# One-core fp32 adapter kernel: dummy matmuls in the first stage, another order of the x loads and of one store, last chunks in parts, new tables

### What is the reference?

```python
# B, L, DIM, BN, H = 4, 1024, 512, 128, 128; everything is fp32; h = cond_256, (4, 128)
dWd = ((h @ Wdd.T + bdd) * 0.1).reshape(B, BN, DIM)     # Wdd: (65536, 128), 33.5 MB
dWu = ((h @ Wdu.T + bdu) * 0.1).reshape(B, DIM, BN)     # Wdu: (65536, 128), 33.5 MB
down = relu(einsum('bld,bnd->bln', x, Wd + dWd) + bd)
up = einsum('bln,bdn->bld', down, Wu + dWu) + bu
return x + up                                           # x: (4, 1024, 512), 8.4 MB
```

### What was edited?

Wdd's last turn is written out. In it, x's piece 0 is loaded ahead of Wdd's last chunk, which comes in two halves; x units 0 and 1 are turned before the last two Wdd chunks are summed. Every turn but the first has one or two dummy matmuls (128x512, into a bank that is not in use) behind most of its chunks. The store of batch 0's first half of columns (1 MB) goes ahead of Wdu's chunk 14. Chunk 14 comes in two halves, chunk 15 in a half and two quarters, each turned by DVE as it lands. The tables of x units, down products and up units are new: 4 x units and 2 down products ahead of Wdu's steps instead of 2 and 1, and 20 up units that pass through ACT and POOL instead of 21. 19 units lie ahead of the last sum, as before.

```diff
-UNITS += [(b, i, 2, 0, HALF) for b in range(EARLY, B) for i in range(0, I, 2)][:-2]
-UNITS += [(b, i, 4, 2 * QD, QD) for b in range(EARLY) for i in range(0, I, 4)]
-UNITS += [(2, 0, 4, 2 * QD, QD), (2, 4, 2, 2 * QD, QD), (2, 6, 2, 2 * QD, QD)]
+UNITS += [(2, i, 2, 0, HALF) for i in range(0, I, 2)]
+UNITS += [(3, i, 2, 0, HALF) for i in range(0, 4, 2)]
+UNITS += [(b, i, 4, 2 * QD, QD) for b in range(B - 1) for i in range(0, I, 4)]
 UNITS += [(0, 0, 2, 3 * QD, QD), (0, 2, 2, 3 * QD, QD), (0, 4, 4, 3 * QD, QD)]
 UNITS += [(b, i, 4, 3 * QD, QD) for b in range(1, B - 1) for i in range(0, I, 4)]
-UNITS += [(B - 1, i, 2, HALF, HALF) for i in range(0, I - 4, 2)]
-UNITS += [(B - 1, i, 2, c, HALF) for i in range(I - 4, I, 2) for c in (0, HALF)]
+UNITS += [(3, i, 2, HALF, HALF) for i in range(0, 4, 2)]
+UNITS += [(B - 1, i, 2, c, HALF) for i in range(4, I, 2) for c in (0, HALF)]
 UP_UNITS = len(UNITS)
 BANK_COLS = 2 * HALF
-POOL_UNITS = 21
+POOL_UNITS = 20
...
-TURN_AT = {0: 2, 1: 3, 2: 4, 3: 5, 4: 6, 5: 7, 8: 8, 9: 9, 10: 10, 11: 11, 12: 12, 13: 13}
-DOWN_AT = {0: 1, 1: 2, 2: 3, 3: 4, 4: 5, 5: 6, 6: 7, 9: 8, 10: 9, 11: 10, 12: 11, 13: 12, 15: 13}
-LAST_DOWNS = (DOWN_UNITS - 2, DOWN_UNITS - 1)
-assert list(TURN_AT.values()) == list(range(2, LAST_DOWNS[0]))
-assert list(DOWN_AT.values()) == list(range(1, LAST_DOWNS[0]))
-UP_COUNT = {8: 1, 9: 1, 14: 2, 16: 1, 17: 1, 18: 2, 19: 1, 20: 2, 21: 1, 22: 1, 23: 1, 24: 1, 25: 1, 26: 1, 27: 1, 28: 1}
+EARLY_TURNS, EARLY_DOWNS = 4, 2
+TURN_AT = {0: 4, 1: 5, 3: 6, 4: 7, 5: 8, 7: 9, 9: 10, 11: 11, 15: 12, 18: 13}
+DOWN_AT = {0: 2, 1: 3, 3: 4, 4: 5, 5: 6, 6: 7, 7: 8, 8: 9, 10: 10, 12: 11, 15: 12, 19: 13}
+LATE = (DOWN_UNITS - 2, DOWN_UNITS - 1)
+assert list(TURN_AT.values()) == list(range(EARLY_TURNS, LATE[0]))
+assert list(DOWN_AT.values()) == list(range(EARLY_DOWNS, LATE[0]))
+UP_COUNT = {9: 1, 11: 1, 13: 1, 14: 1, 16: 2, 17: 1, 18: 1, 20: 1, 21: 2, 22: 1, 23: 2, 24: 1, 25: 1, 26: 1,
+            27: 1, 28: 1}
...
+UP_BEFORE_DOWN = {LATE[0]: POOL_UNITS + 7, LATE[1]: POOL_UNITS + 9}
+assert UP_BEFORE_LAST == POOL_UNITS - 1
...
-X_LOAD_AT = {0: 0, 2: 1, 4: 2, 6: 3, 10: 4, 12: 5, 14: 6}
-
-
-
-STORES = [(b, slice(0, I), slice(0, HALF)) for b in range(B - 1)] + [(B - 1, slice(0, 4), slice(0, HALF))]
+X_LOAD_AT = {0: 1, 2: 2, 4: 3, 6: 4, 8: 5, 12: 6}
...
+def is_first(it):
+
+    return isinstance(it, int) and it == 0
...
+            def load_halves(chunk, slot, summed, half_sem):
+                sp.wait_ge(chunk_summed, summed)
+                half = K * H // 2
+                sp.dma_start(w[:, slot, 0:half], chunk[:, 0:half]).then_inc(w_loaded[slot], 16)
+                sp.dma_start(w[:, slot, half:K * H], chunk[:, half:K * H]).then_inc(half_sem, 16)
+
+            def load_last(chunk, slot, summed):
+                sp.wait_ge(chunk_summed, summed)
+                for n, (k0, k1) in enumerate(LAST_K):
+                    sp.dma_start(w[:, slot, k0 * H:k1 * H], chunk[:, k0 * H:k1 * H]
+                                 ).then_inc(last_loaded[n] if n else w_loaded[slot], 16)
+
             def load_x(h):
                 b, i = X_PIECES[h]
                 sp.dma_start(xs[:, b, i], x_rows[b, :, i]).then_inc(x_loaded[h], 16)
...
             def turn(it):
                 for u in range(TURN_CHUNKS):
                     c = TURN_CHUNKS * it + u
+                    if isinstance(it, int) and c == CHUNKS - 1:
+                        load_x(0)
+                        load_halves(wdd_chunks[c], u, c - RING_D + 1, half_loaded_d)
+                        continue
...
             turn(0)
-            with sp.Fori(1, TURNS) as it:
+            with sp.Fori(1, TURNS - 1) as it:
                 turn(it)
+            turn(TURNS - 1)
 
             for t in range(CHUNKS):
                 if 2 * t in X_LOAD_AT:
                     load_x(X_LOAD_AT[2 * t])
+                if t == HALVED:
+                    store(*STORES[0])
                 summed = CHUNKS + t - RING_U + 1 if t >= RING_U else CHUNKS + t - RING_D + 1 if t < RING_D else None
-                if t < CHUNKS - 1:
+                if t < HALVED:
                     load_chunk(wdu_chunks[t], slot_u(t), summed)
-                    continue
-                sp.wait_ge(chunk_summed, summed)
-                half = K * H // 2
-                sp.dma_start(w[:, slot_u(t), 0:half], wdu_chunks[t, :, 0:half]).then_inc(w_loaded[slot_u(t)], 16)
-                sp.dma_start(w[:, slot_u(t), half:K * H], wdu_chunks[t, :, half:K * H]).then_inc(last_loaded, 16)
+                elif t < CHUNKS - 1:
+                    load_halves(wdu_chunks[t], slot_u(t), summed, half_loaded[t - HALVED])
+                else:
+                    load_last(wdu_chunks[t], slot_u(t), summed)
...
+                    if isinstance(it, int) and TURN_CHUNKS * it + u == CHUNKS - 1:
+                        transpose(u, *LAST_K[0])
+                        dve.wait_ge(half_loaded_d, 16)
+                        for k0, k1 in LAST_K[1:]:
+                            transpose(u, k0, k1)
+                        continue
...
-            for t in range(CHUNKS - 1):
+            for t in range(CHUNKS):
                 dve.wait_ge(w_loaded[slot_u(t)], 16 * loads_u(t))
-                transpose(slot_u(t), 0, K)
-            t = CHUNKS - 1
-            dve.wait_ge(w_loaded[slot_u(t)], 16 * loads_u(t))
-            transpose(slot_u(t), *LAST_K[0])
-            dve.wait_ge(last_loaded, 16)
-            for k0, k1 in LAST_K[1:]:
-                transpose(slot_u(t), k0, k1)
+                if t < HALVED:
+                    transpose(slot_u(t), 0, K)
+                    continue
+                transpose(slot_u(t), 0, K // 2)
+                if t < CHUNKS - 1:
+                    dve.wait_ge(half_loaded[t - HALVED], 16)
+                    transpose(slot_u(t), K // 2, K)
+                    continue
+                for n in range(1, len(LAST_K)):
+                    dve.wait_ge(last_loaded[n], 16)
+                    transpose(slot_u(t), *LAST_K[n])
...
+            copy_group(GROUPS - 3, (GROUPS - 3) % 2)
+            store_group(GROUPS - 3)
+            copy_group(GROUPS - 2, (GROUPS - 2) % 2)
+            copy_x_unit(0)
+            copy_x_unit(1)
+            store_group(GROUPS - 2)
             copy_group(GROUPS - 1, (GROUPS - 1) % 2)
-            copy_x_unit(0)
+            copy_x(4)
             store_group(GROUPS - 1)
-            copy_x_unit(1)
+            copy_x(5)
             act.wait_ge(bd_ready, 1)
             copy_down(0)
+            copy_x_unit(3)
+            copy_down(1)
...
+            def sum_last(first_turned, slot, a):
+
+                for n, (k0, k1) in enumerate(LAST_K):
+                    sum_chunk(first_turned + n, 1, slot, a, k0, k1, final=k1 == K)
+
+            def keep_busy(count):
+
+
+                for _ in range(count):
+                    nc.tensor.matmul(bank[0][:, 0:D], ident[:], base_d[:], start=True, stop=True)
+
             def turn(it):
                 for u in range(TURN_CHUNKS):
                     c, low, n = TURN_CHUNKS * it + u, u % LOWS, u // LOWS
                     if low == 0 and later(it, 1):
                         pe.wait_ge(g_ready, 2 * it + n - 1)
+                    if isinstance(it, int) and c == CHUNKS - 1:
+                        sum_last(CHUNKS, u, acc[n])
+                        continue
+                    if isinstance(it, int) and c == CHUNKS - 2:
+                        turn_x_unit(0)
+                        turn_x_unit(1)
+                        turn_down_group(GROUPS - 2, 0)
...
+                        if not (isinstance(it, int) and it == TURNS - 1):
+                            turn_down_group(2 * it, 0)
+                    if not is_first(it) and not (isinstance(it, int) and u == LOWS):
+                        keep_busy(1 if u % LOWS == 0 else 2)
...
+            turn_x(4)
             turn_down_group(GROUPS - 1, (GROUPS - 1) % 2)
-            turn_x_unit(1)
+            turn_x(5)
             down_unit(0)
+            turn_x_unit(3)
+            down_unit(1)
...
+            turned = CHUNKS + len(LAST_K) - 1 + CHUNKS + CHUNKS - 1 - HALVED
+            sum_last(turned, slot_u(CHUNKS - 1), acc[1])
+            up_unit(UP_BEFORE_LAST)
             turn_up_group(2 * GROUPS - 1)
-            turn_x_unit(LAST_DOWNS[1])
-            for e in range(UP_BEFORE_SUM, UP_BEFORE_DOWNS[0]):
-                up_unit(e)
-            down_unit(LAST_DOWNS[0])
-            for e in range(UP_BEFORE_DOWNS[0], UP_BEFORE_DOWNS[1]):
-                up_unit(e)
-            down_unit(LAST_DOWNS[1])
-            for e in range(UP_BEFORE_DOWNS[1], UP_UNITS):
+            first = POOL_UNITS
+            for j in LATE:
+                turn_x_unit(j)
+            for j in LATE:
+                for e in range(first, UP_BEFORE_DOWN[j]):
+                    up_unit(e)
+                first = UP_BEFORE_DOWN[j]
+                down_unit(j)
+            for e in range(first, UP_UNITS):
```

(121 more changed lines are left out.)

### What does the profiler show before the change?

How to read it: one execution, slowest core, us unless ns; L and a number is a source line. 1 busy time by engine, 2 the same in 40 slices (tenths; PEclk the granted TensorE clock), 3 DMA queues, 4 the chain that set the end, 5 groups by cost and what they waited for, 6 DMA issues and landing times.

```text
span 208.0 us, 2975 instructions
## 1 busy us (share of the span) xinstructions
PE 168.5 (81%) x1180; PEld 102.2 (49%) x1180; DVE 154.5 (74%) x58; ACT 57.4 (28%) x104; POOL 74.1 (36%) x59
## 2 busy tenths in 40 slices
PE   1045599938494959599999999999999998899991
PEld 0010045514041414178766856687667644569990
DVE  2368999789999999947646794485999988975272
ACT  2000101411111111025444534454435452425100
POOL 2000000000000000009558726987475988569200
PEclk9999999999888878799999999999999999999999
DMA  6999999999999999999999999999999999999897
GB/s 208 438 416 435 422 435 422 428 425 432 425 432 425 435 422 435 419 427 417 435 421 427 416 436 425 411 439 425 432 422 428 428 422 416 416 382 377 295 328 282
DMA packets 14151, 85.10 MB, mean 409 GB/s; under 512 B 950, under 2 KB 8123, under 8 KB 8892
## 3 DMA queue, kind: packets, MB, share of 16 engines
q1 hardware_dynamic: 14128, 84.94, 98.8%
q10 hardware_dynamic: 12, 0.00, 0.0%
HBM read 76.55 MB, written 8.39 MB: 408 GB/s over the span
## 4 chain that ended last, share of the span: by engine, by line
DMA 48%; PE 35%; DVE 13%; SPq 2%; issue 1%; DVEq 0%
DMA w<-in_L_cond_Wdd_dram 26%; DMA w<-in_L_cond_Wdu_dram 22%; PE acc L559 14%; DVE w L327 13%; PE bank L680 9%; PE dn L656 7%; PE bank L645 4%; SPq L250 1%; PE gt L573 1%; PE gt L589 1%; PE gt L576 1%; DVE xs L369 0%; SPq L278 0%; SPq L281 0%; SPq L282 0%
## 5 line engine op out<-in xcount | busy, mean ns | idle before, releaser
L327 DVE STREAM_TRANSPOSE w<-w 128x4096 f32<-128x4096 f32 (+2 forms) x34 | 142.2, 4190 | 38.1 <-DMA w<-in_L_cond_Wdu_dram 24.4
L559 PE MATMUL acc<-w,st 128*32 128x512 f32 (+2 forms) x544 | 73.4, 666 | 32.5 <-DVE w L327 32.5
L506 POOL TENSOR_TENSOR xs<-xs,bu_all 128x1024 f32<-128x1024 f32 x16 | 37.8, 2367 | 102.7 <-PE bank L645 102.6
L559 PEld LDWEIGHTS acc<-w,st 128*32 128x32 f32 x544 | 15.9, 119 | 69.4 <-issue 37.5
L680 PE MATMUL bank<-wu_b,down 128*128 128x128 f32 (+1 forms) x208 | 31.7, 303 | 0.0
L680 PEld LDWEIGHTS bank<-wu_b,down 128*128 128x128 f32 x208 | 27.7, 191 | 7.8 <-issue 5.0
L656 PE MATMUL dn<-xt,wd_b 128*128 128x256 f32 x128 | 30.5, 382 | 0.0
L513 POOL TENSOR_TENSOR xs<-up_s,xs 128x512 f32<-128x512 f32 (+1 forms) x21 | 25.3, 1222 | 11.3 <-ACT up_s L457 11.3
L656 PEld LDWEIGHTS dn<-xt,wd_b 128*128 128x128 f32 x128 | 23.1, 190 | 3.4 <-issue 0.8
L397 ACT ACTIVATE g_rows<-acc 128x512 f32<-128x512 f32 x16 | 9.6, 598 | 39.7 <-PE acc L559 39.7
L439 ACT ACTIVATE xt<-bank 128x512 f32<-128x512 f32 x32 | 17.4, 596 | 8.5 <-PE bank L645 8.5
(11 more groups left out here) (32 smaller groups left out, 31.0 us busy)
## 6 DMA issues: line engine op xcount, KB each, us to landing
w<-in_L_cond_Wdd_dram SPq DMA_DIRECT2D x16, 2048.0 KB, 12.6
w<-in_L_cond_Wdu_dram SPq DMA_DIRECT2D x15, 2048.0 KB, 22.8
xs<-in_x_dram SPq DMA_DIRECT2D x8, 1024.0 KB, 20.9
out_dram<-xs SPq DMA_DIRECT2D x9, 512.0 KB, 4.0
out_dram<-xs SPq DMA_DIRECT2D x3, 1024.0 KB, 21.4
w<-in_L_cond_Wdu_dram SPq DMA_DIRECT2D x2, 1024.0 KB, 16.2
out_dram<-xs SPq DMA_DIRECT2D x2, 256.0 KB, 3.4
base_d<-in_L_cond_Wd_dram SPq DMA_DIRECT2D x1, 256.0 KB, 7.9
```

Source lines behind the costliest of these rows:

```text
L327: nc.vector.transpose(part, part).then_inc(w_turned, 1)
L506: nc.gpsimd.tensor_tensor(xs[:, b, i0:i0 + UNIT_I], xs[:, b, i0:i0 + UNIT_I], bu_pair, ALU.add).then_inc(bu_added, 1)
L559: last = nc.tensor.matmul(a[TILE * place:TILE * (place + 1), k0 * SIDE:k1 * SIDE] .rearrange("p (k l) -> p k l", l=SIDE), st[:, r, low * T ...
```

### How fast was the old version?

| what | value |
|---|---|
| median of 3 runs | 209.91 us |
| the profiled execution, its own time | 209.92 us |
| its span in the profile | 208.0 us |
| PE busy | 168.5 us (81%) |
| DVE busy | 154.5 us (74%) |
| ScalarE (ACT) and GpSimd (POOL) busy | 57.4 and 74.1 us |
| moved by DMA | 85.10 MB, mean 409 GB/s |
| moved per slice of 5.2 us, slices 2 to 35 | 411 to 439 GB/s |
| moved per slice of 5.2 us, the last five | 382, 377, 295, 328, 282 GB/s |

### What was predicted before the run?

Transfers bound the first stage; the last chunks' landing, DVE's turns and 17.3 us of gapless PE work set the end. DVE 0.8 us later, final store 3.2 instead of 3.5 us: net +0.5, 210.4 us, range 208.5 to 211.7.

### Faster or slower?

Change in run time: +0.3%.

The changed kernel takes 210.54 us (median of 8 runs, 210.36 to 210.66), the kernel before 209.86 us beside it: a ratio of 1.003, 95% interval 1.0019 to 1.0041. It is 0.7 us slower. The profiled execution took 210.45 us, its span is 208.7 us instead of 208.0.

The account below looks back on a forecast made before the run.

Parts of the forecast that it names:

- the first stage would give nothing: First stage, 60 to 70 us: bound by transfers at 428 GB/s; dummies may hold PE's clock at 1.0, worth about 0.
- the store would delay the last chunk by 2.8 us: Ahead of Wdu's chunk 14: the 1 MB store takes about 2.8 us, so chunk 14 lands near 179.65, not 176.85.
- the smaller parts would give 2 us of it back: Wdu's chunk 15: DVE, no longer behind, turns its first half in 2.2 us, quarters in 1.1 us each, until 186.55.
- DVE's 0.8 us would be the last sum's and PE's delay, and that the tables change nothing there: Last sum and PE's end: both 0.8 us later; the tables leave PE's 17.3 us of work after that sum the same.
- the last store would land sooner, with one store fewer ahead: Kernel's end: the final store took 3.5 us after DVE's end; with one store fewer ahead of it, perhaps 3.2.

### Why was the prediction right, and one step of it that was not?

The forecast was 210.4 us, 0.5 us above the kernel before; measured are 210.54 us, 0.7 us (0.3%) above it. It named one of the two limits that hold the end and missed the other, which stood only 0.3 us behind it: that the total came out so near is in part luck.

**The cause.** The end moved because the last sum over the chunks moved: it ends at 187.54 instead of 186.47 us, 1.1 us later, and the 17.3 us of TensorE (PE) work behind it are as long as before. The last store then lands 0.4 us sooner behind DVE's end, which leaves 0.7 us. Two limits hold the last sum, and either alone is enough for most of the loss. One is the 1 MB store ahead of Wdu's last two chunks: DVE ends its last quarter at 186.51 instead of 185.76. The other is PE's own queue of work under the new step tables: the last sum ends 1.03 us after DVE instead of 0.71. The tables move x units and down products 12 and 13 to later steps, out of a stretch in which PE then has gaps into one in which it has none, and they put down product 12 right behind its own x unit, where PE waits 0.84 us for ACT's copy. With the store put back alone the kernel took 210.67 us, no gain, since PE was late: DVE was done at 185.59 and the last sums began at 186.09. With the four table entries put back alone it took 210.37 us, hardly a gain, since the chunks were late. With both put back it took 209.44 us, 1.1 us less than the changed kernel and 0.5 us less than the kernel before beside it (209.95 us). PE's queue is shorter with the four entries put back, not gone: the one traced execution of that last kernel, 0.8 us above its median, still has the last sum 1.09 us behind DVE.

The four entries were moved back together. The wait of 0.84 us goes with them, and chunk 13's sum begins 1.16 us earlier (177.22 instead of 178.38), so up to 0.84 of these 1.16 us can be that wait. How much the wait and the moved work each cost alone was not tried.

**That the first stage would give nothing**: right. The dummy matmuls raise the granted clock from 0.83 to 1.00 between 60 and 70 us, and transfers run at 428 and 429 GB/s either way. Without them the kernel took 210.69 us. Their price was near as well: a pair takes 1.91 us in the chain of the changed kernel (at 82.41 us), where 2 x 0.86 was forecast.

**That the store would delay the last chunk by 2.8 us**: right in kind, a little high. Put ahead of chunk 14 on the kernel before, with nothing else, it delayed that chunk by 2.56 us. The load was not let past the store in front of it, 1 MB in 2.56 us. The Trainium skill, in DMA: Bandwidth & Descriptors, section Queues, rings and completion order, says that each DMA engine takes the descriptors of a ring in their order, while a later one may finish its write before an earlier one. The 2.56 us agree with the first; no run here shows the second.

**That the smaller parts would give 2 us of it back**: right. DVE was forecast to end at 186.55 and ended at 186.51; two small errors cancelled, as the last chunk's first half came 0.2 us sooner than forecast and its turns took 4.56 instead of 4.45 us. The parts are worth more than that: put into the kernel before, the same store cost 4.0 us without them and 1.0 us with them. Without them PE stood for 3.23 us, came back at a granted clock of 0.60, and took 3.47 us for a sum of 1.92 us.

**That DVE's 0.8 us would be the last sum's and PE's delay, and that the tables change nothing there**: this is the step that failed. The forecast looked at the work behind the last sum, which is the same indeed, and took for granted that PE would stand ready for DVE's last quarter, as it did in the kernel before with its 2.1 us of gaps in the 35 us up to there. The new tables used those gaps up. As many units lie ahead of the last sum as before, but not in the same places: work that moves from a stretch where PE then idles to one where it is full pushes everything behind it. By this step the kernel with the store put back would have been faster than the changed one; it took 210.67 us against 210.54. PE's end was forecast 0.8 us later and came 1.1 us later; the missing 0.3 us are this step.

**That the last store would land sooner, with one store fewer ahead**: right number, wrong reason, and so luck. The forecast was 3.2 us from DVE's end to the end, where it was 3.5; it takes 3.1 us (208.7 - 205.61). But with the store put back behind the loads it took 3.1 us too (209.1 - 206.03). All five kernels with the new order of the up units and the two last down products took 3.0 to 3.1 us; the two with the store in front and the old order took 3.5 us (chunks whole) and 3.9 us (chunks in parts). It goes with the new order. DMA's share in the windows of 204 to 206 us, with the span still open, before and after:

```profile
204.00:206.00 2.00, 0.00 (x0) 0.00 (x0) 0.48 (x1) 0.00 (x0) 0.00 (x0) 1.00 0.99 395
```

```profile
204.00:206.00 2.00, 0.81 (x4) 0.38 (x2) 1.38 (x2) 0.00 (x0) 0.00 (x0) 1.00 0.64 260
```

Before, the DMA engines were full with the stores ahead (0.99); after, they have room (0.64). Counted from DVE's end the same holds: in the 2 us up to it the share was 1.03 before and 0.51 after. Which part of the new order does it was not tried.

### What carries over to other kernels?

When a tail starts at one sum, list every engine that must reach it and how far behind each is: here the landing and DVE were one limit, TensorE's queue of work the other, 0.3 us apart, and taking away either alone moved the time by less than 0.2 us while taking away both moved it by 1.1 us. Equal work before a deadline is not equal time: look for idle time that a table moves work out of, and for a product placed right behind the copy that it needs (0.84 us here). A store slipped in front of the last loads of a full queue held the load behind it up by its whole length here (2.56 us); if it has to be there, let the loads behind come in parts small enough that the engine that waits for them does not stand still.

### What did the runs show of the hardware?

With nothing but the 1 MB store put ahead of the last two chunks, which stayed whole, PE waited 3.23 us. From 184 to 188 us, when it worked again, the granted clock was 0.60 on average, and the next sum took 3.47 instead of 1.92 us, so that a transfer that was 2.56 us late cost 4.0 us at the end.

Dummy matmuls do not hold the clock in every execution, and at half clock they are dear. In the profiled execution of the kernel with the store and the four table entries put back, the windows from 46 us on, dummies included:

```profile
46.00:57.00 11.00, 10.64 (x50) 4.93 (x50) 9.66 (x4) 0.62 (x1) 0.00 (x0) 0.57 1.01 429
57.00:62.00 5.00, 5.00 (x28) 1.58 (x25) 4.55 (x2) 0.60 (x1) 0.00 (x0) 0.92 0.90 357
```

and PE's timeline:

```profile
52.23 2.02 PE L644 MATMUL bank<-base_d,ident 128*128 128x512 f32 x2
54.18 3.64 PE L600 MATMUL acc<-w,st 128*32 128x512 f32 x16
```

The granted clock was 0.57 over 11 us although PE counted as busy for 10.64 of them; a single dummy (two records) took 2.02 us, where one takes 0.91 us in the chain of the changed kernel. The sum behind it began at 54.18, 3.0 us after DVE had turned its chunk (at 51.20), and the DMA share fell to 0.90 from 57 to 62 us. This execution was 0.8 us above the median of its kernel. One execution does not settle that the dummies cost it: the kernel before, which has none, also has executions 0.8 to 0.9 us above its median (210.74 us and others).
